# An attention and FP4 feed-forward layer: GpSimd's order of work, and the loads and banks of the opening

### What does this kernel compute?

```python
# attention, x of (16, 256, 256)
c_kv = x @ Wdkv.T
q = (x @ Wdq.T @ Wuq.T).reshape(B, T, nh, hs).transpose(0, 2, 1, 3)
q_lat = einsum('bhtd,hdl->bhtl', q, k_eff)          # k_eff from Wdq, Wuq, Wuk
scores = where(causal, einsum('bhtl,bsl->bhts', q_lat, c_kv) / sqrt(hs), min)
ctx = einsum('bhts,bsl->bhtl', softmax(scores), c_kv)
y = einsum('bhtl,hld->bhtd', ctx, v_eff)            # v_eff from Wuv, Wo
x = layernorm(x + y)
# MXFP4 of a weight, blocks of 32
amax = max(abs(wb), axis=1, keepdims=True)
scales = exp2(floor(log2(maximum(amax, 1e-30))) - 2.0)
q = sign(wb / scales) * FP4_GRID[digitize(abs(wb / scales), FP4_MIDS)]
# feed-forward, 256 -> 1024 -> 256
x = layernorm(x + gelu(x @ w_up + up_bias) @ w_dn + dn_bias)
```

### Which lines change?

GpSimd now makes both low parts (q and k) ahead of its quantisation steps, and then steps 7, 10, 12, 13 and 14 in a row, ahead of the two residual additions; steps 10 and 13 were VectorE's. VectorE's slots move: 3 to 6 are at u = 3, 8 and 9 at u = 7, 11 at u = 9. In the opening, VectorE makes batch 0's cc_low ahead of the copies of woT, up_bias and foldT; batch 1 has banks of its own for its transposes and its down projection, with the ScalarE work for them moved forward; three small weight loads are issued by ScalarE, and x of batches 1 and 2 earlier; the threshold rows (constants in the stacks) of batches 1 and 2 wait until batch 0's cc2 is complete; the up weights are loaded one step later and the down weights two steps later, under semaphores of their own.

```diff
...
         doubled = sem("doubled")
-        ffn_loaded = sem("ffn_loaded")
+        up_loaded, dn_loaded = sem("up_loaded"), sem("dn_loaded")
         const_made = sem("const_made")
         rows_set = sem("rows_set")
-        thr_made, thr_set = sem("thr_made"), sem("thr_set")
+        thr_made, thr_set = sem("thr_made"), [sem(f"thr_set{t}") for t in range(3)]
         fold_ps = sem("fold_ps")
...
             sem(n) for n in ("y_ready", "rs_done", "yn_done", "resid_done", "stats_done"))
-        quant = sem("quant")
+        quant, quant_begun = sem("quant"), sem("quant_begun")
...
-        Q_SLOTS = ((), (), (1, 2), (3, 4), (5,), (6,), (8,), (9, 10), (11,), (), (13,), ())
+        Q_SLOTS = ((), (), (1, 2), (3, 4, 5, 6), (), (), (), (8, 9), (), (11,), (), ())
         rstd_chain = sem("rstd_chain")
...
+            def x_bank(b):
+                return bank[3] if b.known == 1 else PROJ[0]
+
+            def cc_bank(b):
+                return bank[2] if b.known == 1 else PROJ[1]
+
             def per_block(t):
...
                     sp.dma_start(x_in[0][:], x_v[:, 0:TB, :]).then_inc(x_loaded[0], 16)
-                    sp.dma_start(wuq2[:, :, 0:L], Wuq.rearrange("(c p) l -> p c l", p=P)).then_inc(wuq_loaded, 16)
                     sp.dma_start(wo, Wo.rearrange("(c p) m -> p c m", p=P)).then_inc(wo_loaded, 16)
-                    sp.dma_start(wuk2[:, :, 0:L], Wuk.rearrange("(c p) l -> p c l", p=P)).then_inc(wuk_loaded, 16)
-                    sp.dma_start(wuv2[:, :, 0:L], Wuv.rearrange("(c p) l -> p c l", p=P)).then_inc(wuv_loaded, 16)
+                    sp.dma_start(x_in[1][:], x_v[:, TB:2 * TB, :]).then_inc(x_loaded[1], 16)
                     sp.dma_start(up_b_rows[:], up_b.rearrange("(f p) -> f p", p=P)).then_inc(up_b_loaded, 16)
-                    sp.dma_start(x_in[1][:], x_v[:, TB:2 * TB, :]).then_inc(x_loaded[1], 16)
+                    sp.dma_start(x_in[2][:], x_v[:, 2 * TB:3 * TB, :]).then_inc(x_loaded[2], 16)
...
-                        if live(i, s + 3) and not (i is None and s + 3 < 2):
+                        if live(i, s + 3) and not (i is None and s + 3 < 3):
                             b = Batch(i, s + 3)
...
                                 for done, names, parts, stk in ((qs, Q_PARTS, qp, q_stk), (ks, K_PARTS, kp, k_stk)):
-                                    if stk is k_stk and part < 2 and i is None and s == -2:
+                                    if stk is k_stk and part < 1 and i is None and s == -2:
                                         continue
...
-                        if i is None and s == -2:
-                            sp.dma_start(w_raw[:, CC * F:], dn_w.rearrange("(f p) c -> p f c", p=P)).then_inc(ffn_loaded, 16)
-                            sp.dma_start(dn_bias[:], dn_b.partition_broadcast(P)).then_inc(ffn_loaded, 16)
                         if live(i, s + 3):
...
                                          cc_low[L:2 * L, :].bitcast(F32)).then_inc(cc_stacked[b.m], 16)
-                        if i is None and s == -3:
-                            sp.dma_start(w_raw[:, 0:CC * F], up_w.rearrange("(c p) f -> p c f", p=P)).then_inc(ffn_loaded, 16)
+                        if i is None and s == -2:
+                            sp.dma_start(w_raw[:, 0:CC * F], up_w.rearrange("(c p) f -> p c f", p=P)).then_inc(up_loaded, 16)
+                        if i is None and s == 0:
+                            sp.dma_start(w_raw[:, CC * F:], dn_w.rearrange("(f p) c -> p f c", p=P)).then_inc(dn_loaded, 16)
+                            sp.dma_start(dn_bias[:], dn_b.partition_broadcast(P)).then_inc(dn_loaded, 16)
...
                         if u == 0:
-                            if b.known == 0:
-                                pe.wait_ge(thr_set, 6 * 16)
+                            if b.known is not None and b.known < 3:
+                                pe.wait_ge(thr_set[b.m], 2 * 16)
                             pe.wait_ge(stk_loaded[b.m], (b.round + 1) * (16 * 2 * NPROD))
...
                         pe.wait_ge(x_loaded[b.m], (b.round + 1) * 16)
-                        if b.after(1):
+                        if b.after(2):
                             pe.wait_ge(k_rest, b.n)
...
                             for t in range(TB):
-                                last = nc.tensor.transpose(PROJ[0][:, c * T + t * P:c * T + (t + 1) * P],
+                                last = nc.tensor.transpose(x_bank(b)[:, c * T + t * P:c * T + (t + 1) * P],
                                                            x_in[b.m][:, t, c * P:(c + 1) * P], ident[:])
...
                             pe.wait_ge(v_saved, b.n - 1)
-                        elif b.after(1):
-                            pe.wait_ge(q_rest, b.n)
                         for c in range(CC):
-                            last = mm(PROJ[1][:, 0:T], wdT[:, c, :], xT[:, c, :], start=c == 0, stop=c == CC - 1)
+                            last = mm(cc_bank(b)[:, 0:T], wdT[:, c, :], xT[:, c, :], start=c == 0, stop=c == CC - 1)
                         last.then_inc(cc_ready, 1)
-                    def projection(b, w, which, ps, ready):
+                    def projection(b, w, which, ps, ready, rest):
                         pe.wait_ge(cc_stacked[b.m], (b.round + 1) * 32)
+                        if b.known == 1:
+                            pe.wait_ge(rest, 1)
                         if ps is PROJ[0] and b.after(4):
...
                             if u == 1 and has_far:
-                                projection(far, wq2, 0, PROJ[1], q_ready)
+                                projection(far, wq2, 0, PROJ[1], q_ready, q_rest)
                             if u == 1 and has_now:
...
                             if u == 2 and has_far:
-                                projection(far, wk2, 1, PROJ[0], k_ready)
+                                if s == -2:
+                                    pe.wait_ge(fold_sb, 9)
+                                    pe.wait_ge(fold_high, 5)
+                                projection(far, wk2, 1, PROJ[0], k_ready, k_rest)
                             if u == 4 and has_nxt:
...
-                    pe.wait_ge(fold_sb, 3)
+                    pe.wait_ge(fold_sb, 5)
                     pe.wait_ge(doubled, 3)
...
-                    pe.wait_ge(fold_sb, 4)
+                    pe.wait_ge(fold_sb, 6)
                     for m in range(CC):
...
                     last.then_inc(fold_ps, 1)
-                    pe.wait_ge(fold_sb, 9)
-                    pe.wait_ge(fold_high, 5)
+                    pe.wait_ge(fold_high, 2)
...
-                        for part, done in enumerate((k_hi, k_mid)):
-                            act.wait_ge(done, b.n + 1)
-                            for r in range(NPROD):
-                                if K_PARTS[r] == part:
-                                    act.dma_start(
-                                        k_stk[b.m][r:MROW:NPROD, :, :].rearrange("d (h c) t -> d h (c t)", c=CC),
-                                        kp[part][:, :, :].rearrange("p c t -> p (c t)")).then_inc(stk_loaded[b.m], 16)
+                        act.wait_ge(k_hi, b.n + 1)
+                        for r in range(NPROD):
+                            if K_PARTS[r] == 0:
+                                act.dma_start(
+                                    k_stk[b.m][r:MROW:NPROD, :, :].rearrange("d (h c) t -> d h (c t)", c=CC),
+                                    kp[0][:, :, :].rearrange("p c t -> p (c t)")).then_inc(stk_loaded[b.m], 16)
...
                             act.wait_ge(cc_ready, b.n)
-                        nc.scalar.activation(xT[:, :, :], PROJ[0][:, :].rearrange("p (c t) -> p c t", c=CC),
+                        nc.scalar.activation(xT[:, :, :], x_bank(b)[:, :].rearrange("p (c t) -> p c t", c=CC),
                                              ACT.Copy).then_inc(xT_saved, 1)
...
-                        nc.scalar.activation(cc2[b.m][:, :, :], PROJ[1][:, 0:T].unsqueeze(1).to_broadcast([P, 2, T]),
+                        nc.scalar.activation(cc2[b.m][:, :, :], cc_bank(b)[:, 0:T].unsqueeze(1).to_broadcast([P, 2, T]),
                                              ACT.Copy).then_inc(cc_high, 1)
...
                                 if s == 0:
-                                    act.wait_ge(ffn_loaded, 3 * 16)
+                                    act.wait_ge(up_loaded, 16)
+                                if s == 3:
+                                    act.wait_ge(dn_loaded, 2 * 16)
                                 slice_in(now.n)
...
                                 if i is None and s == -2:
+                                    save_cc(farther)
                                     stack_k(far)
-                            if u == 5 and has_farther:
+                            if u == (2 if i is None and s == -2 else 5) and has_farther:
                                 save_xT(farther)
-                            if u == 7 and has_farther:
```

(60 more changed lines are left out.)

### Where does the old version spend its time?

How to read it: one execution, slowest core, us unless ns; L and a number is a source line. 1 busy time by engine, 2 the same in 40 slices (tenths; PEclk the granted TensorE clock), 3 DMA queues, 4 the chain that set the end, 5 groups by cost and what they waited for, 6 DMA issues and landing times. The chain is left out here.

```text
span 463.1 us, 13482 instructions
## 1 busy us (share of the span) xinstructions
PE 400.0 (86%) x4917; PEld 314.6 (68%) x4917; DVE 373.0 (81%) x888; ACT 295.4 (64%) x535; POOL 165.4 (36%) x308
## 2 busy tenths in 40 slices
PE   6348989999999988998999989858999999999980
PEld 4226667776776766676676667436999888888870
DVE  3217889999999999999999998677656886786776
ACT  2213667787786777777678665645777666667650
POOL 8101214333432433333333241234007347347451
PEclk9657899999999999999999998886999999999995
DMA  6695545554545554554454450000000100110112
GB/s 114 147 245 149 147 136 159 140 145 117 159 131 136 140 156 121 142 139 129 128 149 140 108 137 26 4 2 1 1 1 0 47 27 21 45 45 0 47 45 92
DMA packets 47014, 44.25 MB, mean 96 GB/s; under 512 B 5378, under 2 KB 46602, under 8 KB 46960
## 3 DMA queue, kind: packets, MB, share of 16 engines
q1 hardware_dynamic: 45952, 42.42, 32.7%
q0 software_dynamic: 288, 0.42, 1.2%
q10 hardware_dynamic: 720, 0.66, 0.6%
HBM read 11.21 MB, written 4.19 MB: 33 GB/s over the span
## 5 line engine op out<-in xcount | busy, mean ns | idle before, releaser
L583 ACT ACTIVATE p<-bank 128x512 f32<-128x512 f32 x192 | 111.1, 603 | 60.1 <-PE bank L320 59.9
L805 DVE TENSOR_REDUCE nmax<-bank 128x4 f32<-128x512 f32 x192 | 129.1, 680 | 13.3 <-PE bank L320 11.7
L320 PE MATMUL bank<-k_stk,q_stk 103*128 103x128 bf16 x768 | 77.1, 225 | 4.8 <-DVE nmax L805 2.8
L320 PE MATMUL bank<-q_stk,k_stk 106*128 106x128 bf16 x768 | 75.1, 221 | 3.0 <-DMA q_stk<-nmT 3.0
L320 PE MATMUL bank<-p,v_sb 128*32 128x256 f32 (+1 forms) x1024 | 69.3, 343 | 0.1
L1239 DVE TENSOR_TENSOR h_lo<-h_f,h_hi 128x512 fp32r<-128x512 f32 x64 | 52.9, 835 | 19.9 <-ACT h_hi L1136 19.8
L1128 ACT ACTIVATE h_f<-bank,up_bias 128x512 f32<-128x512 f32 x64 | 44.1, 688 | 38.2 <-PE bank L1091 36.3
L1101 PE MATMUL bank<-w_q,h_hi 128*128 128x256 f32 x256 | 65.9, 291 | 0.7 <-DVE h_lo L1239 0.5
L1101 PE MATMUL bank<-w_q,h_lo 128*128 128x256 f32 x256 | 63.9, 280 | 0.0
L320 PEld LDWEIGHTS bank<-k_stk,q_stk 103*128 103x128 bf16 x768 | 46.6, 99 | 20.6 <-DVE nmax L805 5.1
L320 PEld LDWEIGHTS bank<-q_stk,k_stk 106*128 106x128 bf16 x768 | 51.4, 99 | 5.8 <-DMA q_stk<-nmT 3.6
(11 more groups left out here) (147 smaller groups left out, 719.3 us busy)
## 6 DMA issues: line engine op xcount, KB each, us to landing
q_stk<-q_part SPq DMA_DIRECT2D x96, 128.0 KB, 2.4
k_stk<-k_part SPq DMA_DIRECT2D x91, 128.0 KB, 2.4
x_in<-in_L_attn_x_dram SPq DMA_DIRECT2D x16, 256.0 KB, 3.5
xr<-in_L_attn_x_dram SPq DMA_DIRECT2D x16, 256.0 KB, 3.5
out_dram<-y SPq DMA_DIRECT2D x8, 512.0 KB, 3.0
cc<-cc_low SPq DMA_DIRECT2D x32, 64.0 KB, 2.0
w_raw<-in_L_ffn_up_kernel_dram SPq DMA_DIRECT2D x1, 1024.0 KB, 6.2
w_raw<-n_L_ffn_down_kernel_dram SPq DMA_DIRECT2D x1, 1024.0 KB, 7.5
```

The source lines that it names most:

```text
L320: return nc.tensor.matmul(o, lhsT, rhs, start=start, stop=stop, **kw)
L583: nc.scalar.activation(dst, PS2[u % 2][:, :].rearrange("p (h q) -> p h q", h=G), ACT.Exp, scale=SCALE).then_inc(exp_done, 1)
L805: nc.vector.tensor_reduce(nmax[:, u % 3, h0:h0 + G], PS1[u % 2][:, :].rearrange("p (h k) -> p h k", h=G), axis=AX_X, op=ALU.max, negate=Tr ...
```

### How long did it take before?

| what | value |
|---|---|
| median of 3 runs | 466.54 us |
| the profiled execution, its own time | 464.81 us |
| its span in the profile | 463.1 us |
| TensorE (PE) busy | 400.0 us, 86% |
| VectorE (DVE) busy | 373.0 us, 81% |
| ScalarE (ACT) busy | 295.4 us, 64% |
| GpSimd (POOL) busy | 165.4 us, 36% |
| mean granted TensorE clock | 0.941 |
| first 22 us: PE, DVE busy; DMA share | 10.16, 6.88 us; 0.61 |
| 22 to 44 us: PE, DVE busy; DMA share | 14.19, 8.50 us; 0.78 |
| 320 to 463 us (feed-forward): PE, DVE busy | 128.54, 105.62 us |

### What was predicted before the run?

The prediction took TensorE's waits for copies to bound the opening and VectorE, with TensorE close behind, the attention loop: 466.5 - 8 (opening) - 8 (loop) = 450.5 us, between 442 and 459.

### Did it help?

The edit cost 1.0% of the run time.

| kernel | time, median | ratio to before, 95% interval |
|---|---|---|
| before | 465.69 us | |
| changed | 471.61 us (468.12 to 472.66) | 1.010 (1.0078 to 1.0122) |

The account below looks back on a forecast made before the run.

Parts of the forecast that it names:

- TensorE's 1 us of idle time: Attention loop: TensorE had only 3.3 us idle in 56, about 1 us of a 16.5 us step.
- That VectorE's relief shortens the step: Attention loop: VectorE sets the pace, TensorE close behind; VectorE gets 1.6 us a step free, so the step falls.
- The step falls by 0.6 at the likeliest: Attention loop: of VectorE's 1.6 us freed a step, 0.6 us shortens the 16.5 us step, limited by TensorE's idle time.
- the loop's term of the sum: Attention loop: the step's fall of 0.6 us, over 14 steps, saves 8 us.
- The way to the other side: Loop's step ends: GpSimd's new steps come late or collide with VectorE's short operations, 0.7 us a step; opening gains 5; 471 us.
- The outcome, within 2%: Whole kernel: chance 0.18 for a time within 2%, against 0.79 for faster by over 2% and 0.03 for slower.
- The opening, 8 us: Opening: batch 0's projection about 4 us earlier, first scores 6 or 7, batch 1 freed by own banks; 8 us off.
- The later weight load: Opening: keeping the 1 MB weight load out of the copies' way helps bring batch 0's projection forward about 4 us.

### Why was the prediction wrong?

The change was forecast to save 16 us, 8 in the opening and 8 in the loop, and it cost 5.9 (471.61 against 465.69 us). The main cause is the new order of work on GpSimd and VectorE: put alone into the kernel before, it made the kernel 4.1 us slower (470.44 against 466.37 us). It takes about 1.8 us a step off VectorE (0.29, 0.56 and 0.95 us, which the prediction added up to 1.6; its result went by TensorE's 1 us of idle time, so that this changes nothing) and gives back more than that is worth at two places.

- **That VectorE's relief shortens the step: right.** With quantisation steps 10 and 13 left out altogether the kernel took 458.8 us, 7.5 us less than before (466.4). Nor was the relief itself missing from the change: step 8 fell from 1.23 to 0.28 us, as it no longer met GpSimd's k subtraction.
- **"The step falls by 0.6 at the likeliest": wrong, and the step of the argument that failed.** This is the loop's term of the sum, 8 us. The steady step went from 16.5 to 16.7 us. The sum counted only what the new order takes off VectorE, not what it puts beside VectorE's other operations. The first of GpSimd's two residual additions moved from ahead of step 14 to behind it, later in the step, where it stood beside the cast of the maxima, a short operation of VectorE that TensorE waits for: 0.66 us instead of 0.18. When both additions were held back until the maxima were split, the step fell from 16.68 to 16.20 us and the kernel took 463.7 us.
- **The new slots were not costed.** Four of the small steps now stand together in unit 3 of the step, ahead of the k remainder, for which TensorE's x transposes wait. That costs 0.35 us in every step; in two early ones step 6 also meets GpSimd's q subtraction and takes 1.15 us instead of 0.17, so that two periods last 17.6 us. With steps 5 and 6 back in their old slots all these steps took 16.33 us, and the kernel 465.6. With both repairs the step is 15.85 us and the kernel takes 458.4 us, so that the relief of 0.6 us a step was there all along: 0.63 us less, 0.48 more for the cast and 0.35 more for the slots make the 0.2 us more that were measured.
- **The way to the other side was named, with the right place:** collisions with VectorE's short operations at the end of each step, 0.7 us a step more, an opening that gains only 5 us, so 471 us. That this is nearly the time measured is in part luck. The steady steps are 0.2 us longer; of the 9 us that the profiled loop loses behind its first period, 5.1 come in the one period with the load of the down weights, which that account doesn't name, and the opening alone gained 2.6 us. The outcome, within 2%, had been given 0.18, too little: the one collision in the trace of before (step 8 beside the k subtraction) was enough to ask of each moved GpSimd operation what VectorE does at its new time.
- **The opening, 8 us: mis-sized.** Step 1 of the quantisation first starts 5.5 us earlier. Batch 0's projection came 5.2 us earlier, more than the 4 forecast, but its first scores only 2.3 us earlier instead of 6 or 7, since TensorE then stood 9.6 us for copies into the stacks. Batch 1's projection gained 5.4 us. All of this is read from the quickest of the ten executions.
- **The later weight load was read as a gain only.** The 1 MB of down weights is now issued in front of the copy of batch 1's maxima, where TensorE stands 3.6 us, and then has a mean granted clock of 0.58, mostly its lower level (1.2 GHz), over 4 us; that step is 5.1 us longer. With the load behind that copy the kernel took 467.6 us, 4 us less than as changed, while a wait of 2.45 us arose at the next batch's stacks. With the opening and the loads alone, and GpSimd's part undone, the kernel took 463.8 us: 2.6 us gained of the 8 (0.1 to 2.9 by the interval).

The two parts alone make 1.5 us by addition, the whole change 5.9 (by the ratios 2 and 4.7 us). The load's step is 2.2 us longer with both than with the opening alone; why the copies meet worse there was not tried, nor was the load put where neither the maxima nor the stacks wait for it. The third part of the difference, 1.3 us behind the last step of the pipeline, was not followed up. Nor is the opening's lead sure to be there in the usual execution of the changed kernel: its profile is of one that took 468.12 us, 3.5 less than the median, with a granted clock of 0.99 from 44 to 52 us. Three kernels with the same opening (the residual additions held back, steps 5 and 6 back in their slots, and both) show 0.50 to 0.55 there, a first period of 17.2 to 17.4 us instead of 15.0, and a third step that begins 1.4 to 3.2 us behind the kernel before's. If the other nine executions ran like that, the opening gained nothing in them, and most of the 4.4 us that the two parts leave unexplained would be found; their mean clocks point that way (0.939 to 0.943 in eight of the nine against 0.950), but none of them was profiled.

As to the blocked operations: the Trainium skill, "SBUF — State Buffer", section "SBUF: two separate sides", says that GpSimd and VectorE share a pair of ports as an exclusive lock, held for a whole instruction, that a VectorE operation needs in a two-port mode or, against a GpSimd operation that reads SBUF, with two inputs in SBUF. The traces agree as to the blocking; in which mode VectorE's operations ran, no row shows: the cast started 0.11 us behind GpSimd's addition and ended 0.04 us behind it, and step 6, started 0.03 us behind the q subtraction, ended with it, while started 0.04 us ahead of it, it took its usual 0.17 us.

### What carries over to other kernels?

Before an operation of GpSimd is moved, lay its new time beside VectorE's timeline: a short cast or scalar operation from SBUF to SBUF that started just behind a GpSimd operation ended with it (0.66 us for 0.18, 1.15 for 0.17), and that hurts where another engine waits for the result. Spread small dependent operations over slots ahead of nothing urgent; VectorE's busy time from 88 to 144 us fell by 8% here while the step got longer. A large load in a queue has to be placed by what small copy comes behind it; moved one place back here, it cost 4 us less, but a new wait of 2.45 us stood at the next copies. And before a profile is compared with another, see where its execution lies among the others: here one of the two was 3.5 us under its median.

### What was not expected of the hardware?

On GpSimd two operations of the same kind and shape differed by 2.7 times: by the profile step 10 (tensor_scalar, max and multiply, 128x256 f32) took 1.07 us and step 13 (min and max) 0.40 us, each in all 16 steps. On VectorE they had taken 0.29 and, beside a GpSimd addition, 0.56 us. And 0.07 us decided over 1 us a step: step 6 either 0.04 us ahead of GpSimd's subtraction or 0.03 us behind it.
